# A recurrent layer in 512 steps: the order of the opening's loads, one more group of projections ahead of a product, and GpSimd's subtraction at another place of the step

## The edit

The loads of W and U_z come first, then the biases, C, the second block of x, U_r and U_h, and the last two blocks of x. The splits run in the order R, Z, C, UZ, and the first projections stand ahead of the products of cond and C. BEFORE_C goes from 2 to 3. GpSimd's subtraction stands between kept and result of the set's first step, where it stood behind result; ScalarE's three passes over x come one step earlier each, the high half's one set earlier by count.

```
-    BEFORE_C = 2
+    BEFORE_C = 3
-    SUM_STEP, WHOLE_STEP, HIGH_STEP, TURN_AHEAD = 2, 3, 0, 3
+    SUM_STEP, WHOLE_STEP, HIGH_STEP, LOW_STEP, TURN_AHEAD = 1, 2, 3, 0, 3
-    SPLITS = (UZ, R, Z, C)
+    SPLITS = (R, Z, C, UZ)
@@ sync
+            load_x(0, 0)
+            for g, m in enumerate((W_r, W_z, W_h)):
+                load_weights(w_stage[:, g], m, s_w_in[g])
+            load_weights(u[:, Z], U_z, s_u_in[Z])
             (biases)
-            for n in range(BUFS):
-                load_x(n, n)
             for g, c in enumerate((C_r, C_z, C_h)):
                 load_weights(c_w[:, g], c, s_c_in[g])
-            load_weights(u[:, Z], U_z, s_u_in[Z])
-            for g, m in enumerate((W_r, W_z, W_h)):
-                load_weights(w_stage[:, g], m, s_w_in[g])
+            load_x(1, 1)
             load_weights(u[:, R], U_r, s_u_in[R])
             load_weights(u[:, C], U_h, s_u_in[C])
+            for n in range(2, BUFS):
+                load_x(n, n)
@@ gpsimd, step
                 nc.gpsimd.tensor_tensor(kept[:], keep[:], state[:, (tt - 1) % SLOTS], ALU.mult).then_inc(kept_ready, 1)
+                if tt % SET == LOW_STEP and not (last and m == STEPS // SET):
+                    sets = i * (STEPS // SET) + (m + 1)
+                    rest_of_x(m % 2, sets if first or last else pool.snap(sets))
...
                 nc.gpsimd.tensor_tensor(result[o][:, t], x_nat[j % BUFS][:, t], state[:, tt % SLOTS], ALU.add)\
                     .then_inc(out_ready, 1)
-                if tt % SET == HIGH_STEP and not (last and m == STEPS // SET):
-                    sets = i * (STEPS // SET) + (m + 1)
-                    rest_of_x(m % 2, sets if first or last else pool.snap(sets))
@@ tensor, ahead of the products of cond and C
+            pe.wait_ge(s_all_sum, 1)
+            for m, g in enumerate(SPLITS):
+                pe.wait_ge(s_w_top, m + 1)
+                total(banks[0][:, Z, m:m + 1], all_sum, w_top[:, g:g + 1]).then_inc(s_w_total, 1)
+                pe.wait_ge(s_w_up, m + 1)
+            pe.wait_ge(s_w_hi, G)
+            pe.wait_ge(s_w_lo, G)
+            for s in range(2):
+                pe.wait_ge(x_t_ready, s + 1)
+                project(s, s, 0, GROUPS)
@@ scalar, step
-                if t == HIGH_STEP and more(1):
-                    act.wait_ge(x_t_ready, count(SET * now_m + TURN_AHEAD))
-                    high_x(m + 1)
+                if t == HIGH_STEP and more(2):
+                    act.wait_ge(x_t_ready, count(SET * (now_m + 1)))
+                    high_x(m + 2)
@@ vector, opening
+            top_of_w(0)
+            for m in range(1, G + 1):
+                top_of_w(m)
+                rest_of_w(m - 1)
+            rest_of_w(G)
             dve.wait_ge(s_bias_in, 16 * J * G)
             (base from the products of C and the biases)
-            top_of_w(0)
             scales_of_z()
-            for m in range(1, G + 1):
-                top_of_w(m)
-                rest_of_w(m - 1)
-            rest_of_w(G)
```

More of the change, by code:

```diff
@@ L268, in _ @@
                     nc.tensor.matmul(banks[k][:, g], zeros[:, 0:P], zeros[:], start=True, stop=True).then_inc(s_bits, 1)
[L269 to L273, removed]
             pe.wait_ge(s_w_hi, G + 1)
             pe.wait_ge(s_w_lo, G + 1)
-            for s in range(2):
-                pe.wait_ge(x_t_ready, s + 1)
-                project(s, s, 0, GROUPS)
             for g in range(G):
@@ L332, in _ @@
             high_x(0)
+            act.wait_ge(x_scaled, 2)
+            act.wait_ge(x_lo_ready, 1)
+            whole_x(1)
+            high_x(1)
+            for m, g in enumerate(SPLITS):
+                act.wait_ge(s_w_up, m + 1)
+                nc.scalar.activation(split_of(g, 0), stage_of(g), ACT.Copy, scale=w_up[:, g:g + 1]).then_inc(s_w_hi, 1)
             act.wait_ge(x_in[1], 16 * J)
@@ L335, in _ @@
             sum_x(2, 0)
[L336 to L341, removed]
             act.wait_ge(s_z_scale, 1)
@@ L435, in top_of_w @@
                 power = w_pow[:, g:g + 1]
-                link(V.tensor_copy(power, p_bank[0][:, G * N + 2 + g:G * N + 3 + g]))
+                link(V.tensor_copy(power, banks[0][:, Z, m:m + 1]))
                 link(exponent_of(power, power))
```

## The program it belongs to

```
for t in range(512):                    # x: 32 x 512 x 512, h: 32 x 512, float32
    z = sigmoid(x[:, t] @ W_z + h @ U_z + cond @ C_z + b_z)
    r = sigmoid(x[:, t] @ W_r + h @ U_r + cond @ C_r + b_r)
    c = tanh(x[:, t] @ W + (r * h) @ U + cond @ C + b)
    h = (1 - z) * h + z * c
    out[:, t] = x[:, t] + h
```

## Where the time went without the edit

| what | value |
|---|---|
| median of three runs | 2455.28 us (2454.91 to 2456.19) |
| profiled execution, its time and span | 2454.7 us, 2452.5 us |
| PE, DVE, ACT, POOL busy | 95%, 76%, 43%, 26% |
| chain that ended last | PE 87%, DVE 9% |
| starts of the product h @ U_r in three following steps | 1203.43, 1207.95, 1212.86 us |
| the same, in two steps at the end that project nothing | 2438.63, 2443.14 us |
| DMA in the first 80 us | 11.88 MB, the last of it near 62.5 us |
| granted clock, 50 to 75 us and 75 to 100 us | 0.58 and 1.00 |

### Its profile

How to read it: one execution, slowest core, us unless ns; L and a number is a source line. 1 busy time by engine, 2 the same in 40 slices (tenths; PEclk the granted TensorE clock), 3 DMA queues, 4 the chain that set the end, 5 groups by cost and what they waited for, 6 DMA issues and landing times.

```text
span 2452.5 us, 186249 instructions
## 1 busy us (share of the span) xinstructions
PE 2334.5 (95%) x83078; PEld 1921.6 (78%) x83078; DVE 1864.7 (76%) x7717; ACT 1045.2 (43%) x3091; POOL 629.8 (26%) x1165
## 2 busy tenths in 40 slices
PE   1999999999999999999999999999999999999998
PEld 1788887888788887888878888788887888878887
DVE  3777777777777777777777777777777777777776
ACT  1444444444444444444444444444444444444443
POOL 0222222222222222222222222222222222222222
PEclk8999999999999999999999999999999999999999
DMA  9101101101101101101111011011011011011000
GB/s 187 25 18 35 35 18 35 35 18 35 35 18 35 35 18 35 30 22 35 26 26 35 18 34 35 18 35 35 17 35 35 18 35 35 18 35 35 18 18 20
DMA packets 145362, 78.17 MB, mean 32 GB/s; under 512 B 9024, under 2 KB 140608, under 8 KB 145216
## 3 DMA queue, kind: packets, MB, share of 16 engines
q1 hardware_dynamic: 145216, 76.84, 13.1%
HBM read 43.25 MB, written 33.55 MB: 31 GB/s over the span
## 4 chain that ended last, share of the span: by engine, by line
PE 87%; DVE 9%; issue 1%; SPq 1%; ACT 1%; DMA 1%; ACTq 0%; POOLq 0%; POOL 0%; DVEq 0%
PE p_bank L231 40%; PE banks L223 34%; PE banks L253 12%; DVE h_lo L503 6%; DVE banks L424 2%; DMA w_stage<-in_L_cond_W_r_dram 1%; SPq L135 0%; ACT L352 0%; SPq L130 0%; PE p_bank L239 0%; DVE w_lo L446 0%; DVE w_top L432 0%; SPq L141 0%; ACT L350 0%; ACT gate_r L352 0%
## 5 line engine op out<-in xcount | busy, mean ns | idle before, releaser
L231 PE MATMUL p_bank<-w_hi,x_t 128*32 128x384 f16 x16384 | 1101.4, 327 | 5.7 <-DVE w_lo L446 5.7
L231 PE MATMUL p_bank<-w_lo,x_t 128*32 128x384 f16 x8192 | 704.0, 326 | 0.0
L231 PEld LDWEIGHTS p_bank<-w_hi,x_t 128*32 128x32 f16 x16384 | 467.4, 97 | 129.7 <-issue 6.0
L223 PE MATMUL banks<-u,reset_t 128*32 128x128 f32 x16384 | 551.0, 275 | 7.3 <-DVE reset_t L517 6.0
L223 PE MATMUL banks<-u,h_t 128*32 128x128 f32 x16384 | 540.0, 273 | 2.9 <-DVE h_t L533 2.9
L223 PEld LDWEIGHTS banks<-u,reset_t 128*32 128x32 f32 x16384 | 417.5, 109 | 151.9 <-DVE reset_t L517 129.4
L424 DVE SCALAR_TENSOR_TENSOR banks<-p_bank,x_down,base 128x128 f32<-128x128 f32 x1536 | 478.6, 342 | 47.3 <-PE p_bank L231 9.2
L223 PEld LDWEIGHTS banks<-u,h_t 128*32 128x32 f32 x16384 | 465.9, 110 | 45.8 <-DVE h_t L533 1.9
L202 POOL TENSOR_TENSOR result<-x_nat,state 128x128 f32<-128x128 f32 x512 | 234.2, 457 | 910.0 <-DVE state L531 910.0
L196 POOL TENSOR_TENSOR kept<-keep,state 128x128 f32<-128x128 f32 x512 | 234.5, 458 | 893.5 <-ACT keep L354 893.5
L515 DVE TENSOR_TENSOR reset<-gate_r,state 128x64 f32<-128x64 f32 x1024 | 208.6, 204 | 188.4 <-ACT gate_r L352 188.3
(11 more groups left out here) (55 smaller groups left out, 1884.9 us busy)
## 6 DMA issues: line engine op xcount, KB each, us to landing
x_nat<-in_x_dram SPq DMA_DIRECT2D x256, 128.0 KB, 3.1
out_dram<-result SPq DMA_DIRECT2D x256, 128.0 KB, 2.7
c_w<-in_L_cond_C_r_dram SPq DMA_DIRECT2D x4, 256.0 KB, 7.5
c_w<-in_L_cond_C_z_dram SPq DMA_DIRECT2D x4, 256.0 KB, 10.6
c_w<-in_L_cond_C_dram SPq DMA_DIRECT2D x4, 256.0 KB, 13.7
u<-in_L_cond_U_z_dram SPq DMA_DIRECT2D x4, 256.0 KB, 16.6
w_stage<-in_L_cond_W_r_dram SPq DMA_DIRECT2D x4, 256.0 KB, 17.9
w_stage<-in_L_cond_W_z_dram SPq DMA_DIRECT2D x4, 256.0 KB, 17.7
```

The costliest lines, as they stand in the source:

```text
L223: last = nc.tensor.matmul(out[part(j)], turned[:, part(q)], weights[:, q, cols(j)], start=first and q == 0, stop=q == Q - 1, skip_group_ch ...
L231: last = nc.tensor.matmul(p_bank[k][part(j), 0:G * N], x_t[:, c, part(q), a], w[b][:, :, q, cols(j)], start=f == 0, stop=f == GROUPS - 1, ...
```

## On the chip

New time over old: 0.9614, so faster.

| kernel | median us | ratio to before, 95% interval |
|---|---|---|
| before | 2455.72 | |
| changed | 2360.41 | 0.9614 [0.9597, 0.963] |

The profiled execution has a span of 2358.3 us; TensorE is busy 97% of it, VectorE 74%.

What follows compares the result with a forecast made beforehand. The prediction took the opening before the first step and the serial chain of 512 steps, not TensorE's fill, as the bounds. With 16 us from the opening and nothing net from the steps, 2455.3 - 16 = 2439 us, range 2427 to 2447.

Steps and rivals of the forecast that it cites:

- the opening: Before the first step: loading W first lets splits and projections run while C and U arrive; gain of 16 us.
- the steps: The 512 steps, a serial chain: the changes there are worth between -3 and +3 us together.
- The step that failed: Plain steps, 4.52 us: the chain sets them, so a third projection group ahead of C gains nothing.
- The subtraction on taken: One step in four: GpSimd's moved subtraction holds VectorE's taken, 0.37 us on the chain against 0.39 us before.
- the lower clock: First steps: TensorE idles before them and starts at a lower granted clock; 2.5 us added.
- The case of a taken not held at all: Steps with the moved subtraction: the opposite surprise, taken not held, would give about 2390 us; no chance of its own given.

## Afterwards

### Why the prediction was right about the sign and missed the size

The forecast was 2439 us, in a range from 2427 to 2447 us: 16 us from the opening, nothing from the steps. Measured were 2360.4 us, 95.3 us less than before: 12.4 us from the new opening, 83.0 us from the steps. In the steps two changes worked together, the third group and the place of GpSimd's subtraction, and either of them taken back costs 55 to 57 us.

**The main cause: array time ahead of one product, in every step.** The kernel before had two of twelve projection groups ahead of the product of the reset state, the other ten behind it. The last of those ten still occupied the matrix array when the next step's h @ U_r had its operand, and that product starts the longest chain of the step. With three groups ahead one group (0.16 us) leaves that place and goes where the array had been idle for reset_t. The changed kernel with two groups again took 2415.1 us, 54.7 us more. Before, the same spot read so in the timeline:

```profile
1203.43 0.95 PEld L223 LDWEIGHTS banks<-u,h_t 128*32 128x32 f32 x32
...
1203.59 1.06 PE L223 MATMUL banks<-u,h_t 128*32 128x128 f32 x32
...
1204.72 0.28 ACT L352 ACTIVATE gate_r<-banks 128x128 f32<-128x128 f32 x1 [0.63 <-PE banks L223]
...
1205.59 0.81 PEld L223 LDWEIGHTS banks<-u,reset_t 128*32 128x32 f32 x32 [0.27 <-DVE reset_t L517]
```

The matmuls start 0.16 us behind the first weight load, and gate_r comes 1.13 us behind the matmuls. In the changed kernel the loads start at 1224.01, the matmuls at 1224.03 and gate_r at 1225.16 us: 1.13 us again, and 0.14 us of the gap gone. The Trainium skill's page "TensorE: Matmul & The Clock Gate", section "Step-by-step: what each phase is for", says that weight loads are pulled ahead of matmuls in flight while the matmuls keep their order; these rows agree, with loads 0.16 us ahead of the first matmul where a projection group was in its way.

**The step that failed: "the chain sets it, not TensorE's fill. A third group ahead of C fills an idle stretch and gains nothing."** The third group was put at nothing and is worth 0.15 us in every plain step (4.52 to 4.37 us). The step rested on two equal numbers, 4.52 us for a plain step and 4.51 us for a step at the very end that projects nothing. They are equal by chance. Here is that last full step of the kernel before, from its timeline:

```profile
2438.63 0.84 PEld L223 LDWEIGHTS banks<-u,h_t 128*32 128x32 f32 x32 [0.16 <-issue]
2438.68 1.06 PE L223 MATMUL banks<-u,h_t 128*32 128x128 f32 x32
...
2440.66 0.81 PEld L223 LDWEIGHTS banks<-u,reset_t 128*32 128x32 f32 x32 [0.43 <-DVE reset_t L517]
...
2441.81 0.28 ACT L357 ACTIVATE gate_c<-banks 128x128 f32<-128x128 f32 x1 [0.74 <-PE banks L223]
2442.19 0.29 DVE L527 TENSOR_TENSOR taken<-gate_c,gate_z 128x128 f32<-128x128 f32 x1 [0.69 <-ACT gate_c L357]
...
2442.78 0.24 DVE L533 STREAM_TRANSPOSE h_t<-state 128x64 f32<-128x64 f32 x1
...
2443.14 0.84 PEld L223 LDWEIGHTS banks<-u,h_t 128*32 128x32 f32 x32 [1.66 <-issue]
```

Its first part, from the loads on h_t to the loads on reset_t, takes 2.03 us, as in the changed kernel (2.02 us), not 2.16 us as in a plain step of before. Its second part takes 2.48 us for 2.36 us: taken starts 0.38 us after gate_c instead of 0.31 us, and the loads start 0.12 us after the end of the first half of h_t instead of 0.05 us. Two differences of opposite sign gave the same sum. The last steps also run other code: TensorE's last eight steps are written out behind its loop, and VectorE turns no x in its last three. One row of the page would have warned: the weight loads on h_t had stood idle for h_t only 1.9 us in 512 steps, so they came straight off the loads of the projections, with the matmuls of a projection still ahead of theirs. In the changed kernel they wait 125.2 us for h_t, and only now is the chain through the other engines the limit there.

**Three is the right count, not a direction.** With four groups the kernel took 2419.5 us: matmuls on reset_t then start 0.16 us behind their weight loads, and h_t is late by the same time. The gain is a balance between two waits, and 0.16 us on either side of it costs 55 to 59 us.

**The subtraction on taken: the hold came as forecast, and both of its prices were wrong.** The prediction had GpSimd's subtraction hold taken, for 0.37 us on the chain, against 0.39 us that the held h_lo cost: no gain. In the changed kernel taken is held until 0.15 us after the subtraction's end at 1227.94 us, and goes from 0.29 to 0.53 us. The Trainium skill's page "SBUF — State Buffer", section "Who interferes with whom", says that a VectorE instruction with two SBUF inputs contends with a GpSimd instruction that reads SBUF, and that the order of issue decides which of two such instructions blocks. These rows agree: the subtraction had started 0.90 us ahead of taken, and in the kernel before it had started 0.16 us ahead of h_lo, which took 1.27 us. With the subtraction cut to a quarter of its columns, so that it misses taken and part of the computation is left out, the kernel took 2331.1 us, so the held taken costs 29.3 us in all, about 0.25 us a set. The held h_lo costs more than 0.39 us once three groups stand ahead of the reset product: with the subtraction put back the step took 5.07 us, 0.70 us over a plain one, and the kernel 2417.8 us, 57.4 us more.

**So the two parts are worth more together than apart.** On top of the new opening (2443.4 us) the third group alone brings 25.6 us (2417.8 us), the moved subtraction alone 28.3 us (2415.1 us), and both 83.0 us. ScalarE's passes over x stand one step earlier in all three of these kernels; the steps with the third group alone take the same times with and without that, to 0.01 us. The third group alone loses 0.17 us a set where the late h_lo has it in the way. The moved subtraction alone, for which the prediction allowed 3 us either way, makes its own step 0.32 us longer and the next one 0.15 us shorter, since a late h_t finds the array free: 0.17 us a set instead of the 0.39 us that the held h_lo cost. Together all plain steps take 4.37 us and only taken's hold is left.

**The opening: right in mechanism, 3.6 us too large.** The new opening alone brought 12.4 us where 16 us was forecast. The prediction had all loads down by 62.5 us before and U_h near 53 us after. By the traces the last piece of U_h landed at 64.72 us before and at 55.98 us in the kernel with the new opening alone, and the first product started at 56.41 us there. Its first step then took 6.81 us from that start to its result, where it took 4.47 us before, and a later step took another 0.65 us more, where 2.5 us was allowed for the lower clock. How much of the 2.34 us is the clock is not shown: the product takes 1.94 us instead of 1.06 us, at a granted clock of 0.50, but TensorE also stands idle for 0.42 us in that step with no wait that the profile shows. In the changed kernel, where the first step takes 7.50 us, that idle time is 1.27 us.

**The range.** The case of a taken not held at all was given as about 2390 us; the kernel is below that with taken held. No case had the fill on the path, and 2427 us as the lower end left no room for it.

### What to carry to other kernels

When TensorE fills gaps of a serial chain with other work, read for each product on the chain what released its weight loads and how far its matmuls start behind them: a gap of one group there is time on the chain, though the busy share says nothing of it. Count the filler by both waits it stands between, and stop at the count where both are just waited for. A stretch that lacks the filler, and runs other code, is no floor for one that has it, and two small changes around the same wait have to be costed together.

### What the runs showed of the hardware that was not expected

The delay from one engine's work to the start of the next engine's is not the same in all steps, and the idle time of the waiting engine does not set it. Taken starts 0.31 us after gate_c in all steps but the last three of each kernel, where it starts 0.38 us after it. The 0.38 us came with VectorE idle for 0.69 to 1.20 us, but the first step of the changed kernel has 0.31 us with VectorE idle for 2.00 us:

```profile
61.90 0.28 ACT L363 ACTIVATE gate_c<-banks 128x128 f32<-128x128 f32 x1 [2.40 <-PE banks L226]
...
62.21 0.29 DVE L533 TENSOR_TENSOR taken<-gate_c,gate_z 128x128 f32<-128x128 f32 x1 [2.00 <-ACT gate_c L363]
```

In the last three steps no turn of x stands between VectorE's wait for kept and its wait for gate_c. The weight loads start 0.12 us after h_t in the last eight steps of the kernel before, which TensorE runs behind its loop, with idle times from 0.08 to 1.66 us, and 0.07 us after it inside the loop. No run changed either place alone, so the causes stay open.
